# Mean and variance of eight tiles put together by five operations in place of one per tile

**Profiler page.** How to read it: one execution, slowest core, us unless ns; L and a number is a source line. 1 busy time by engine, 2 the same in 40 slices (tenths; PEclk the granted TensorE clock), 3 DMA queues, 4 the chain that set the end, 5 groups by cost and what they waited for, 6 DMA issues and landing times. The chain is left out here.

```text
span 3612.3 us, 52770 instructions
## 1 busy us (share of the span) xinstructions
PE 2815.2 (78%) x11920; PEld 1620.4 (45%) x11920; DVE 2973.7 (82%) x10375; ACT 2048.4 (57%) x4359; POOL 2506.3 (69%) x2378
## 2 busy tenths in 40 slices
PE   6888888655558888878999999999996556565564
PEld 3566666222225555543444444444443333333332
DVE  8899998999988999987999899998997555555554
ACT  4677777555545555553555555555554555555553
POOL 7666664444456777767777777777774777777775
PEclk8999999888889999989999999999998566666665
DMA  6777776787878999993232333333331212212221
GB/s 186 241 239 246 239 250 221 237 279 262 270 266 277 330 328 336 337 294 105 87 93 88 93 98 100 102 102 102 102 103 51 47 47 47 47 47 48 47 47 32
DMA packets 486330, 584.60 MB, mean 162 GB/s; under 512 B 153659, under 2 KB 261555, under 8 KB 486019
## 3 DMA queue, kind: packets, MB, share of 16 engines
q1 hardware_dynamic: 407619, 444.78, 38.6%
q0 software_dynamic: 78400, 136.45, 12.3%
HBM read 339.55 MB, written 259.65 MB: 166 GB/s over the span
## 5 line engine op out<-in xcount | busy, mean ns | idle before, releaser
L541 POOL DMA_INDIRECT arena<-mem_h,idx x588 | 672.2, 1143 | 204.0 <-issue 177.4
L1142 ACT ACTIVATE arena<-bank 128x512 f32<-128x512 f32 (+3 forms) x686 | 382.6, 577 | 534.2 <-PE bank L1576 157.8
L547 POOL DMA_INDIRECT mem_h<-arena,sidx x392 | 401.6, 1025 | 343.3 <-DMA arena<-mem_h1e 172.9
L541 POOL DMA_INDIRECT arena<-in_xt,idx x392 | 398.7, 1017 | 191.4 <-issue 116.0
L1357 PE MATMUL bank<-ident,arena 128*128 128x128 f32 x1764 | 315.9, 314 | 240.1 <-ACT arena L1312 203.0
L541 POOL DMA_INDIRECT arena<-out_x,arena x392 | 394.4, 1006 | 125.1 <-issue 123.3
L1357 PEld LDWEIGHTS bank<-ident,arena 128*128 128x128 f32 x1764 | 235.1, 161 | 404.4 <-ACT arena L1312 236.3
L1367 PE MATMUL bank<-W,arena 128*128 128x128 f32 x1960 | 404.4, 319 | 0.0
L1367 PEld LDWEIGHTS bank<-W,arena 128*128 128x128 f32 x1960 | 315.6, 219 | 51.0 <-issue 50.3
L911 DVE SCALAR_TENSOR_TENSOR arena<-arena 128x512 f32<-128x512 f32 (+1 forms) x490 | 310.2, 681 | 22.1 <-ACT arena L1142 19.6
L547 POOL DMA_INDIRECT out_x<-arena,sidx x196 | 215.8, 1101 | 96.5 <-issue 58.2
(11 more groups left out here) (238 smaller groups left out, 7090.6 us busy)
## 6 DMA issues: line engine op xcount, KB each, us to landing
mem_h<-arena SPq DMA_DIRECT2D x196, 256.0 KB, 5.4
arena<-mem_x2n SPq DMA_DIRECT2D x196, 256.0 KB, 4.4
out_x<-arena SPq DMA_DIRECT2D x196, 256.0 KB
arena<-mem_gates SPq DMA_DIRECT2D x147, 256.0 KB
arena<-in_x SPq DMA_DIRECT2D x98, 256.0 KB
mem_x2n<-arena SPq DMA_DIRECT2D x98, 256.0 KB
arena<-mem_h1e SPq DMA_DIRECT2D x98, 256.0 KB, 4.5
mem_h2n<-arena SPq DMA_DIRECT2D x98, 256.0 KB
```

The lines of the kernel that those rows point to most:

```text
L541: pool.indirect_dma_start(out=dst[:, t, :], out_offset=None, in_=table, in_offset=bass.IndirectOffsetOnAxis(ap=index[:, t:t + 1], axis=0), ...
L547: pool.indirect_dma_start(out=table, out_offset=bass.IndirectOffsetOnAxis(ap=index[:, t:t + 1], axis=0), in_=src[:, t, :], in_offset=None, ...
L1142: nc.scalar.activation(dst, src, func, **kw).then_inc(done.sem, 1)
```

**Timings so far.**

- median of 3 runs: 3607.2 us (3604.14 to 3609.36)
- profiled execution: its time, its span: 3614.07 us, 3612.3 us
- VectorE (DVE) busy: 2973.7 us, 82%, 10375 instructions
- TensorE (PE) busy: 2815.2 us, 78%
- GpSimd (POOL) busy: 2506.3 us, 69%
- ScalarE (ACT) busy: 2048.4 us, 57%
- aggregations in the two node passes: 392 and 392, median 149 ns recorded each

**Computes.**

```python
def _layernorm(x, axis=-1, eps=1e-05):
    m = jnp.mean(x, axis=axis, keepdims=True)
    v = jnp.var(x, axis=axis, keepdims=True)
    return (x - m) / jnp.sqrt(v + eps)
...
h = jnp.maximum(_layernorm(x, axis=-1), 0.0)
x = x + _L0_gnn_ref(h, src, dst, L0_gnn_W, L0_gnn_b)
h = jnp.maximum(_layernorm(x, axis=-1), 0.0)
x = x + _L1_gnn_ref(h, edge_index, ...)
h = jnp.maximum(_layernorm(x, axis=-1), 0.0)
x = x + _L2_gnn_ref(h, ...)
h = jnp.maximum(_layernorm(x, axis=-1), 0.0)
x = x + _L3_gnn_ref(h, edge_index_t, ...)
```

**Patch.** In the two node passes, whose rounds have eight tiles, the eight `bn_aggr` are replaced by five operations on all eight tiles' statistics. They take the difference and the sum of the two means and the sum of the two sums of squared deviations, then 32 times the difference squared, and add that to the last sum. What is left as variance is 128 times the variance, and as mean twice the mean: the square root's scale (1/128) and the shift's factor (-0.5) make up for it. Two of the five are followed by a wait for their own result. Three small tiles of eight numbers are added for each of the two passes, and a shared buffer is smaller by as much. The norms with four tiles keep `bn_aggr`.

```diff
+                self.by_hand = tiles > T
+                if self.by_hand:
+                    self.df = sb(name + "_df", [P, tiles]); self.sq = sb(name + "_sq", [P, tiles]); self.m2 = sb(name + "_m2", [P, tiles])
...
                 own.step(last)
                 dve.sem_inc(dve_turn, 1)
+                if N.by_hand:
+                    nc.vector.tensor_tensor(out=N.df[:], in0=N.st[:, :, 1], in1=N.st[:, :, 4], op=ALU.subtract)
+                    nc.vector.tensor_tensor(out=N.m2[:], in0=N.st[:, :, 2], in1=N.st[:, :, 5], op=ALU.add)
+                    own.step(nc.vector.tensor_tensor(out=N.mv[:, k % 2, :, 0], in0=N.st[:, :, 1], in1=N.st[:, :, 4], op=ALU.add))
+                    own.step(nc.vector.scalar_tensor_tensor(out=N.sq[:], in0=N.df[:], scalar=32.0, in1=N.df[:],
+                                                            op0=ALU.mult, op1=ALU.mult))
+                    nc.vector.tensor_tensor(out=N.mv[:, k % 2, :, 1], in0=N.m2[:], in1=N.sq[:], op=ALU.add).then_inc(var.sem, 1)
+                    return
                 for t in range(N.tiles):
                     last = nc.vector.bn_aggr(out=N.mv[:, k % 2, t, :], in_=N.st[:, t, :])
                 last.then_inc(var.sem, 1)
...
-                nc.vector.scalar_tensor_tensor(out=N.nb[:, k % 2], in0=N.mv[:, k % 2, :, 0], scalar=-1.0,
+                nc.vector.scalar_tensor_tensor(out=N.nb[:, k % 2], in0=N.mv[:, k % 2, :, 0], scalar=-0.5 if N.by_hand else -1.0,
...
-                nc.scalar.activation(N.sd[:, k % 2], N.mv[:, k % 2, :, 1], ACT.Sqrt, bias=epsc[:, 0:1]).then_inc(std.sem, 1)
+                nc.scalar.activation(N.sd[:, k % 2], N.mv[:, k % 2, :, 1], ACT.Sqrt, bias=epsc[:, 0:1],
+                                     scale=1.0 / D if N.by_hand else 1.0).then_inc(std.sem, 1)
```

More of the change, by code:

```diff
@@ L163, in gnn @@
         ends = sb("ends", [P, NT, 2], I32); posi = sb("posi", [P, NT], I32)
-        ROOM = 42312
+        ROOM = 42264
         arena = sb("arena", [P, ROOM])
```

**Forecast.** VectorE was taken as the bound; 0.67 us added against 0.56 removed, about 0.11 us per round, over 49 rounds in each of two passes made 10.8 us, two thirds counted: 7 us, so 3614 us, range 3606 to 3620.

**Effect.** The kernel needs nearly the same time, 0.35% more.

The changed kernel takes 3624.6 us (median of 9 runs, 3614.63 to 3629.01) against 3609.36 us for the kernel before (9 runs): ratio 1.0035, with a 95% interval of 1.0023 to 1.0047. By that ratio it is slower by 12.6 us (8.3 to 17.0); the medians lie 15.2 us apart. Its time is above the range of 3606 to 3620 us.

A forecast was written before the change was run, and what follows sets the result against it.

The forecast's parts named there:

- the price per round: VectorE's stream in both node passes: five operations add 0.67 us, eight aggregations removed cost 0.56, about 0.11 us longer per round.
- The square root with its new scale: In the two node passes: the scale moved into the square root and the changed constant cost nothing.
- the discount: Both passes: VectorE idle 6% and 8%, additions perhaps shorter than 0.17 us, so two thirds of 10.8 us count, 7 us.
- The sum of 10.8 us: VectorE in both node passes: about 0.11 us more per round, over 49 rounds in each pass, makes 10.8 us.
- the later variance: Variance reaches ScalarE about 0.1 us later; in the second pass it already waits 54.6 us for it, so not free.

**Why the prediction was wrong.**

**The main cause.** Eight aggregations that don't depend on each other cost VectorE 0.56 us per round; the five operations in their place cost 0.66, because two of them wait for the one before. With five operations of the same sizes that read the statistics alone and wait for nothing (this leaves the squared difference out of the variance), the span is 0.42 us, and the kernel takes 3592.95 us instead of 3624.6 (0.9955 of the kernel before, where the change gave 1.0035). Fewer instructions would have gained; the two waits, 0.12 us each, lose more than the fewer instructions gain. Over 98 rounds the 0.10 us more come to 9.8 us, within the measured loss of 12.6 us (8.3 to 17.0).

**Right: the price per round.** The prediction read distances between starts, not recorded lengths, and added 3 x 0.09 + 2 x 0.20 = 0.67 us against 0.56. Measured are 0.66 and 0.67. The square root with its new scale cost nothing, as forecast (median 292 ns before and after in the first pass, 301 in the second). The Trainium skill says in "Vector Engine (DVE) Microarchitecture Reference", in section 5.2, "Measured stream behaviour on trn2", that an instruction costs about 75 ns beside its columns once instructions overlap; the traces agree, with 0.08 to 0.09 us per independent operation on eight numbers. The Trainium skill's "VectorE: DVE Perf Modes" says under "The DRAIN you can't avoid" that a semaphore after each operation costs nothing extra, from copies much longer than these (13.88 us for eight); here an operation's semaphore and the wait for it cost 0.12 us each time, and the measurement decides.

**Wrong: the discount, "I count two thirds, 7 us".** The sum of 10.8 us was cut to 7 because VectorE was idle 6% and 8% of stretches of the two passes, and because the additions might be shorter than taken. They weren't, and the idle time gave no such discount: the measured cost is 12.6 us (8.3 to 17.0), which the full sum fits and 7 doesn't. Where VectorE paces the loop, an idle stretch in it need not be slack; in the second pass much of it is waiting for TensorE's look-up products of the sort, 21.1 us in the kernel before and 24.4 in the changed one. A smaller part of the miss in the absolute time is the start: the kernel before took 3607.2 us in three runs and 3609.36 in nine. The traces show where the loss lies, one trace to a kernel:

- First pass: the three traces with the five operations in it took 576.0, 579.6 and 578.1 us, the three with an unchanged first pass 572.5, 574.8 and 574.2. The means differ by 4.1 us; 48 x 0.10 = 4.8 were to be expected if nothing was absorbed.
- Second pass: 430.5 and 432.3 us with the five operations, 422.8 and 418.4 without: 10.8 us between the means. VectorE's stream, the sum of the distances between starts, accounts for 4.8 of it; another 4.9 is more waiting for TensorE's products (24.4 and 25.8 us against 21.1 and 19.2), at a granted clock of 0.87 against 0.88 and 0.89. Some 1 us isn't accounted for.
- The waits go with TensorE's clock: in eight traces VectorE waited 194 times for these products, each time right behind a pair of products (recorded as four) that took 1.96 us or more, where a fast one takes 1.56. With three more products per half round in the second pass of the kernel before, whose results nobody reads, the clock rose to 0.94, the waits fell to 13.8 us and the kernel took 0.9974 of its time (0.9961 to 0.9988).
- That the change itself brings slower products is less certain. With the extra products in both kernels, the second pass was 412.5 us without the change and 417.3 with it, 4.8 us apart instead of 10.8. But the two traces with an unchanged second pass already lie 4.4 us apart, and in the whole time the change still cost 11.7 us between the medians with the extra products (3601.33 and 3613.0).

4.1 and 10.8 make 14.9 us, within the interval of the result.

**Not needed: the later variance.** The prediction named ScalarE's wait for the variance as a sign that the delay isn't free. It isn't the main mechanism: with the eight aggregations kept and two more operations put behind the variance's signal, so that it came no later in its round, the second pass still grew, to 432.9 us, and the kernel took 3622.55 us, 12.3 us (7.6 to 17.3) more than before, where 0.13 us in each of 98 rounds make 12.7.

**What stays open.** With the five operations in the first pass alone the kernel took 3609.84 us against 3610.44 (0.999 to 1.001), although that pass was longer in the trace; with them in the second alone 3618.06 (1.0008 to 1.003). The second pass's share of the loss is shown in the times, the first pass's only in the traces. The two halves add up to 6.9 us, which is the discounted forecast and less than the 12.6 of the whole change; by their intervals this can be chance. What follows the two passes and the one behind them, the last 2000 us or so, differed by up to 13 us between traces, which a growth of 4 us can't be told from. Apart from the first pass alone, VectorE's stream accounts for every time without the slower products: 9.8 us against 12.6 for the change, 13.7 us gained against 16 without the two waits (10.8 to 21.7), 12.7 against 12.3 with two operations added. So a second loss through TensorE's clock is what the traces suggest, and the times neither need it nor rule it out; nor do they rule out that idle time took in some of the stream and slower products made up for it.

**What to carry to other kernels.**

Price small VectorE operations by the distance between starts, and count how many must wait for the one before: a chain of short dependent operations can cost more than a greater number of independent ones. Idle time of the pacing engine need not be a discount on its work: ask what its wait is for, and whether what it waits for could be faster. To cut such a cost, put independent work between an operation and the one that needs its result (not tried here).

**What the runs showed of the hardware.**

- An independent VectorE operation on 128x8 numbers is recorded at 0.17 us and pushes the next start by 0.08 to 0.09; with a wait for its own result it pushes it by 0.20. An aggregation recorded at 0.15 us pushes by 0.07.
- TensorE's granted clock moved between its levels of 1.2 and 2.4 GHz inside the second pass (0.50 from 789 to 790 us, 1.00 from 797 to 798): the same 128x392 products took 491 to 993 ns each in the kernel before. Extra products that nobody reads made the kernel before faster, 0.9974 of its time (0.9961 to 0.9988). Idle times alone don't tell a slow group from a fast one (1.66 us before one of 2.35 us, 1.69 us before one of 1.56 us), and some slow stretches remained with the extra products.
